# Heavy attention: the loop over six middle sequences written out on three engines

### What does this kernel compute?

```
def heavy_attn(xq, ctx, scores_kv, rms_g, w_q, w_kv, null_kv, w_out):
    xq = rmsnorm(xq, rms_g)
    ctx = rmsnorm(ctx, rms_g)
    q = (xq @ w_q) ...                       # 8 heads of 64
    k, v = ...                               # ctx @ w_kv, null key and value put first
    v = v * scores_kv[:, None, :, None]
    sim = jnp.einsum('bhqd,bhkd->bhqk', q * DH ** (-0.5), k)
    attn = jax.nn.softmax(sim, axis=-1)
    o = jnp.einsum('bhqk,bhkd->bhqd', attn, v)
    return o @ w_out

# in forward(): the result is scaled by the route's score and put on the query rows
routed_out = heavy_attn(xq, xkv, skv, rms_g, w_q_h, w_kv_h, null_kv, w_out_h)
out = out.at[batch_idx, iq].set(routed_out * sq[..., None])
```

### Which lines change?

The hardware loop becomes a loop of the host program that emits the body six times, with the sequence number as a constant. `sequences` is called by TensorE, ScalarE and VectorE. Every target of a wait and every list column in these bodies becomes a constant; the helper `wait` leaves out waits whose target is a constant of zero or less, which the middle sequences do not have.

```diff
         def sequences(eng, body):
 
             body(0, False, True)
-            with eng.Fori(1, BATCH - 1) as b:
+            for b in range(1, BATCH - 1):
                 body(b, True, True)
             body(BATCH - 1, True, False)
```

### What did one profiled run look like?

One profiled execution on the slowest core, in us unless ns is written; L12 is line 12 of the kernel. 1 busy time (PEld: TensorE's weight loads), 2 busy tenths in 40 slices (PEclk: granted clock), 3 DMA queues, 4 the chain that ended last, 5 costly groups with the idle time before them and its releaser, 6 DMA issues. The chain is left out here.

```text
span 4453.8 us, 94287 instructions
## 1 busy us (share of the span) xinstructions
PE 4171.2 (94%) x37152; PEld 3497.8 (79%) x37152; DVE 2893.4 (65%) x5096; ACT 1847.9 (41%) x4838; POOL 876.3 (20%) x661
## 2 busy tenths in 40 slices
PE   5788879999999999999999999689999999999999
PEld 5777757888888888788888888577777777787777
DVE  9888867767666676755555676746464564655645
ACT  7433323434344434334444333225444353443534
POOL 0222102222222222222222222210110101101001
PEclk9999879999999999999999999879999999999999
DMA  8589742222222222212112111220220202202010
GB/s 310 161 234 230 208 142 81 90 85 86 82 91 86 84 93 80 65 58 68 59 58 68 58 60 51 84 57 6 53 47 15 54 8 51 43 20 53 11 41 13
DMA packets 341403, 361.13 MB, mean 81 GB/s; under 512 B 23104, under 2 KB 237376, under 8 KB 340928
## 3 DMA queue, kind: packets, MB, share of 16 engines
q1 hardware_dynamic: 262592, 287.52, 21.5%
q0 software_dynamic: 12288, 33.56, 3.6%
q10 hardware_dynamic: 66048, 33.56, 2.8%
HBM read 228.21 MB, written 76.02 MB: 68 GB/s over the span
## 5 line engine op out<-in xcount | busy, mean ns | idle before, releaser
L1683 POOL TENSOR_TENSOR l_prob<-l_prob,l_inv 128x768 f32<-128x768 f32 x256 | 389.6, 1543 | 1695.9 <-DVE l_inv L1640 1695.9
L1234 ACT ACTIVATE l_prob<-l_ps_s,l_neg_max 128x192 f32<-128x192 f32 x1024 | 419.8, 442 | 7.5 <-DVE l_neg_max L1616 7.3
L2294 DVE TENSOR_REDUCE h_neg_max<-h_ps_s 128x1 f32<-128x1024 f32 x256 | 312.6, 1221 | 165.9 <-PE h_ps_s L2080 163.4
L2215 ACT ACTIVATE h_prob<-h_ps_s,h_neg_max 128x1024 f32<-128x1024 f32 x256 | 285.3, 1114 | 293.4 <-DVE h_neg_max L2297 293.4
L1616 DVE TENSOR_REDUCE l_neg_max<-l_ps_s 128x4 f32<-128x768 f32 x256 | 233.0, 951 | 238.7 <-PE l_ps_s L1003 219.6
L2092 PE MATMUL h_ps_t<-ident,h_prob 128*128 128x128 f32 x2048 | 272.7, 276 | 14.3 <-ACT h_prob L2215 13.8
L2092 PEld LDWEIGHTS h_ps_t<-ident,h_prob 128*128 128x128 f32 x2048 | 228.3, 140 | 62.5 <-issue 27.7
L2104 PEld LDWEIGHTS h_ps_o<-h_probs_t,ahead_then_values 128*64 128x64 f32 x4096 | 220.9, 137 | 43.2 <-issue 39.2
L2351 DVE COPY h_probs_t<-h_ps_t 128x512 f32<-128x512 f32 x256 | 176.7, 690 | 118.1 <-PE h_ps_t L2092 114.5
L2104 PE MATMUL h_ps_o<-h_probs_t,ahead_then_values 128*64 128x128 f32 x4096 | 251.8, 276 | 0.0
L1234 ACT ACTIVATION_READ_ACCUMULATOR l_prob<-l_ps_s,l_neg_max 128x1 f32 x1024 | 235.3, 230 | 0.0
(11 more groups left out here) (385 smaller groups left out, 11139.8 us busy)
## 6 DMA issues: line engine op xcount, KB each, us to landing
toep_back<-taps_padded ACTq DMA_DIRECT2D x32, 1024.0 KB, 10.5
x<-xg SPq DMA_DIRECT2D x64, 512.0 KB, 8.4
l_xin<-x SPq DMA_DIRECT2D x128, 256.0 KB, 3.3
l_xres<-x SPq DMA_DIRECT2D x128, 256.0 KB, 3.1
l_val_side<-l_val SPq DMA_DIRECT2D x256, 128.0 KB, 3.1
out_dram<-l_res SPq DMA_DIRECT2D x128, 256.0 KB, 2.0
ahead_then_values<-x SPq DMA_DIRECT2D x126, 256.0 KB, 3.1
xin<-in_L_attn_x_dram SPq DMA_DIRECT2D x32, 768.0 KB, 6.4
```

What stands on the lines that cost most here:

```text
L1234: last = nc.scalar.activation(prob[t % 2][:, h, pair, :], ps_s[:, h, pair, BOTH], ACT.Exp, bias=neg_max[:, t % 2, h, pair:pair + 1], accum ...
L1683: nc.gpsimd.tensor_tensor(mine, mine, spread(inv[:, t % 2, h, :], [1, PAIRS], [0, WIN + P]), ALU.mult).then_inc(p_normed, 1)
L2215: nc.scalar.activation(prob[i % 2][:, :].rearrange("p (a k) -> p a k", a=2), ps_s[i % 2][:, :, :], ACT.Exp, bias=neg_max[:, qt % 2, h:h + ...
L2294: nc.vector.tensor_reduce(at, ps_s[i % 2][:, :, :].rearrange("p a k -> p (a k)"), AX_X, ALU.max, negate=True).then_inc(max_step, 1)
```

### What were the times without the change?

| What | Value |
|---|---|
| Median of three runs | 4454.83 us |
| The profiled execution's own time | 4455.5 us |
| Its span | 4453.8 us |
| Instructions | 94287 |
| PE (matmuls) busy | 4171.2 us, 94% |
| DVE busy | 2893.4 us, 65% |
| ACT busy | 1847.9 us, 41% |
| POOL busy | 876.3 us, 20% |
| Mean granted TensorE clock | 0.96 |
| q8, the first queue of instructions | 317 packets, 5.19 MB |

### What was predicted before the run?

The prediction took TensorE's matmuls to bound heavy attention. 11.4 us of jump idle time plus 5 us of clock gave 16 us, less 1 us for waits: 4454.8 - 15 = 4440 us, 8 in 10 between 4432 and 4448 us.

### What happened to the run time?

New time over old: 0.9965, so close to no change.

The changed kernel takes 4437.77 us (median of 12 runs, 4427.83 to 4447.53); the kernel before, timed beside it, takes 4453.24 us (4446.7 to 4460.72). The ratio is 0.9965 with a 95% interval of 0.9955 to 0.9974: 15.5 us less.

The account below looks back on a forecast made before the run.

Parts of the forecast that it names:

- TensorE sets the pace and its jump lies on the path: Heavy attention: near-unbroken matmuls, about 188 us a sequence; five TensorE loop jumps of 2.1 to 2.4 us, 11.4 us in all.
- VectorE's own jump is longer, but I take nothing for it: VectorE's jump at the loop's end: what follows is needed only in the second projection, so no gain was counted.
- The clock behind the jump: Projection matmuls after each jump run slowed, 0.63 us instead of 0.39; 1 us for each of five, 5 us together.
- without the idle time the clock should stay up: At the starts of sequences: with the jumps' idle time gone, the granted clock stays up, behind the 5 us.
- The register arithmetic: Arithmetic behind the waits in the looped bodies of three engines: listed as removed, with no time assigned.
- The waits for the exponentials: TensorE arriving earlier than ScalarE may wait longer than the present 12.1 us; 1 us taken off the gain.
- The instruction fetch as the way to a loss: Six straight copies fetched beside gathers and scatters: stalls of about 4 us per sequence, 4463 us; slower given 0.04.

### Why was the prediction right, and where a step of it was off?

The prediction was 4440 us, 15 us less, and 4437.8 us were measured, 15.5 us less. **The main cause is the jump back to the top of the loop, on TensorE and on VectorE alike.** TensorE's takes 3.4 to 3.8 us, nearly all of it beyond the 83 ns of a jump not taken, and left 2.1 to 2.4 us of idle time at the start of five sequences, 11.4 us in all, and this time reads 0.0 us after the change. With TensorE's loop alone written out the gain is 3 to 5 us, with the other two engines' loops alone none, with TensorE's and VectorE's the whole of it.

**TensorE sets the pace and its jump lies on the path: right.** With VectorE and ScalarE written out and TensorE looped, the kernel took 4453.5 us beside 4453.9 us, and 11.2 us of idle time stayed. With the null scores (64 matmuls of 2 columns in each sequence, behind which the clock falls) cut down to 4 of 16 columns, a sequence lasts 174.2 us in straight code and 177.0 to 177.3 us where a jump ends it. The idle time shown is not quite all: the first projection began 3.07 us after the start of the last transposes before the jump, and 0.41 us after it in straight code, 2.66 us where the profile shows 2.41. The other 0.25 us is overlap of neighbouring matmuls, some 1.3 us in five jumps if all are alike, which the prediction left out.

**"VectorE's own jump is longer, but I take nothing for it": right for this change only.** The sum was right to add nothing, but the jump was not free. VectorE made the input of the output projection after 3.9 to 4.4 us of idle time at each of the five jumps, just behind TensorE's gap. With TensorE alone written out the kernel took 4450.7 us, about a third of the gain by its ratio, and TensorE waited 11.9 us for VectorE's input, where it had waited 1.0. With both written out and ScalarE looped it took 4431.4 us, no slower than with all three.

**The clock behind the jump, taken as 5 us of gain: present in size, wrong as a net gain.** In the kernel before, four of five jumps are followed by a stretch at the 1.2 GHz level, eight matmuls at 0.43 us each instead of 0.23 us, 1.6 us a time and 6.5 us in all. All four went. The step that failed is the sentence that without the idle time the clock should stay up: it held at the jumps and not at the null scores, 64 matmuls of 2 columns in each sequence. There the halved clock grew from 62 to 78 us over six sequences between the two traces, five steps of about 1.6 us, some 8 us given back. How much stands there changes from one execution to the next: a trace with ScalarE alone looped, and so with the same code on TensorE and VectorE, had 51 us. The executions together give the net: 174 us lost to the clock over the whole kernel before (mean of 29), 175 us after (12) and 168 us with ScalarE looped (6, the mean good to about 3 us). In place of 5 us the clock gave about nothing. That the change itself moves the halved clock to the null scores is argued and not shown: with the null scores cut down the medians were 14.0 us apart, no more than the 15.5 us with them.

**The register arithmetic, named as removed and given no price: small.** With the null scores cut down, a looped sequence without a jump at its end lasts 174.47 us and a straight one 174.20 us: at most 1.6 us in six. With two bodies in each of three turns, so two jumps left of five and the registers kept, the trace was longer than straight code only in the four sequences next to a jump.

The terms add up for the traces: 11.4 of idle time, 1.3 of overlap, 6.5 of clock at the jumps and 1.6 of registers are 20.8 us; less 8 us at the null scores that is 12.8 us, where 12.2 us were measured. The last sequence gained 1.9 us more, as its clock at the null scores happened to be one step better. The median's 15.5 us agrees with this within its interval of 12 to 20 us. That the prediction's 15 us came so near was partly luck: 5 us of clock that did not come stood in for overlap and registers (2.9 us) and for a last sequence that happened to be shorter (1.9 us).

**The waits for the exponentials, 1 us taken off for them: too much.** Over the same part of the heavy phase they grew from 12.1 to 12.4 us, 14 waits in each.

**The instruction fetch as the way to a loss: did not come.** Straight code brought in fewer bytes of instructions, 5.99 MB against 6.48 MB. For 94287 and 92598 instructions executed that is 69 and 65 bytes for each one, so the loop's bodies were fetched anew in every turn anyway. The packet records show it for each sequence: queue q8 brings 12 or 13 packets of 16 KB in a looped middle sequence and 10 or 11 in a straight one, queue q14 7 to 11 and 3 or 4 of 8 KB. (The Trainium skill, "Advanced Engine Details and Errata", section "ISA Cache", gives TensorE 128 KB in lines of 16 KB or 256 instructions; a body of some 2600 matmuls and weight loads would be about ten such lines by it, an estimate from that page. The trace agrees: 10 or 11 packets of 16 KB in a straight sequence.)

**What the jump waits for** was not in the prediction. At 17 jumps back of TensorE in four traces one 16 KB packet of instructions was on its way, and the jump ended 1.35 to 1.5 us after the end of the packet. With two bodies in each turn and the full null scores two such packets lay in each of the two jumps, took 1.7 to 2.1 us each, and the jumps took 4.8 and 5.1 us; with the null scores cut down there was one again, and they took 3.7 us. That the jump waits for this fetch is read from the times, no run changed the fetch alone, and why two packets came there is not known.

What stays open: with two bodies in each turn and the full null scores the kernel took 4455.0 us beside 4453.9 us, no gain in spite of three jumps fewer. The longer jumps use up only part of it: its trace, of the fastest of twelve runs, has the six middle sequences 6.8 us shorter than before. In the twelve runs together 181 us went to the clock, beside 174 us in the kernel before; why, no run shows.

### What carries over to other kernels?

A hardware loop whose long body runs on the busiest engine costs that engine about 2.7 us for each jump back here, and the clock can add 1.6 us: look at the branch at the loop's own line and at the idle time "issue" before the body's first instruction, and count jumps, not iterations' arithmetic. Write the loop out on every engine that delivers something early in the body, since the second engine's jump waits right behind the first one's. Where a stretch of tiny matmuls halves the clock, one trace of each kernel can differ there by as much as a small gain (51 to 78 us of halved clock here): compare traces from the phase that was changed on, and the granted clock over many executions.

### What was not expected of the hardware?

- A taken conditional jump took TensorE's sequencer 3.4 to 3.9 us, and 4.8 and 5.1 us where two 16 KB packets of instructions lay in it; one that fell through took 83 ns.
- The clock fell behind four of five jumps in the kernel before and behind one of five in the same loop with the null scores cut down, each of the ten after 2.1 to 2.5 us of idle time: the length of the gap alone doesn't decide it.
- Sequences of the same straight code lasted 184.2, 185.9 or 187.4 us, by 7, 10 or 14 us of halved clock at the null scores; without these they lasted 174.2 us within 0.02 us, six times in a row. Cutting 64 small matmuls to 4 in each of eight sequences saved 95 us in straight code.
- The code ahead of the heavy phase, the same in all kernels, ended between 2923.8 and 2945.5 us in the traces, which is more than the change is worth.
